# Exponentials by key tile and two or four heads, with other filling products, DMA queues, PSUM banks and order of the maxima

### Which function is being tuned?

```python
# x: (4, 1024, 128)
def mix(x, Wq, bq, Wk, bk, Wv, bv, Wo, bo):        # 16 heads of 8
    q = exp(-0.5 * square(x @ Wq + bq)); k = exp(-0.5 * square(x @ Wk + bk)); v = x @ Wv + bv
    return (sum_per_head(q * k) * v) @ Wo + bo
def attention(h, wq, wk, wv, wo, bo):              # causal, 16 heads of 8
    scores = where(later_key, -inf, q_heads @ k_heads.T)
    return (softmax(scores / sqrt(8)) @ v_heads) @ wo + bo
def moe(h, gate_w, w1, w2, w3):                    # 8 experts, hidden size 256, the best 2 weighted
    out_e = (silu(h @ w1[e]) * (h @ w2[e])) @ w3[e]     # for all experts, all rows
    return sum(weight[e] * out_e)
x = x + mix(layernorm(x))
y = layernorm(x)
y = y + attention(layernorm(y) * s1 + t1, ...)
y = y + moe(layernorm(y) * s2 + t2, ...)
out = x + y
```

### What does the change do?

An exponential unit was one head over a pair of key tiles: two products of up to 256 columns into one bank, one product of the mask with 128 columns, one activation; 96 units. It is now one key tile with two heads (256 or 192 queries) or four heads (128 or 64 queries), one product of up to 512 columns and one mask product on the causal tiles; 80 units. The `up` of the first half have one bank for the first eight and three banks after the maxima. The late single products get a bank of their own, `down` 3 to 7 another. The order of the early maxima, the priority of the first stage's chunks and the number, length and end of filling products differ. The query rows go out from ScalarE's queue, the key operand's row of ones goes by one DMA, the values' operand is 9 instead of 32 wide and isn't cleared, and the clearing of the query operand is spread over three engines.

```diff
-WARM_UP = 16
-FILLED = 0.8
-FILL_FIRST = 25.0
+WARM_UP = 8
+FILLED = 0.7
+FILLER = 2 * P
+FILL_FIRST, CHUNK_FIRST = 25.0, 3.0
+EASE = 0.3
-MAXIMA = [(c, t, i, 0) for t in range(TH) for c in range(NG) for i in HEAD_ORDER] + \
+EARLY_MAXIMA = [(c + a, t) for c in range(0, NG, 2) for t in range(TH) for a in range(2)]
+MAXIMA = [(c, t, i, 0) for c, t in EARLY_MAXIMA for i in HEAD_ORDER] + \
     [(c, t, i, at) for c in range(NG, NCTX) for t in range(TH, TQ) for at in (0, BANK) for i in HEAD_ORDER]
+EXPS = [(m, s, i, n) for m, (c, j) in enumerate(PAIRS) for s in range(2)
+        for n in [min(HG, BANK // tile_of(c, j + s)[1])] for i in range(0, HG, n)]
+MANY_UPS = 8
+UP_BANKS = (7, 0, 1)
+TAIL_BANK = 4
+MISC_DOWNS = 3
+def bank_of(kind, n):
+    if kind == "down":
+        return MISC_BANK if n < MISC_DOWNS else LATE_DOWN_BANK if n < EXPERTS else None
+    if kind in ("turn_att", "project", "turn_z", "gate") and n == 1:
+        return TAIL_BANK
+    return MISC_BANK if kind in RELEASED else None
+def up_before(u):
+    return u - 1 if u <= MANY_UPS else max(u - 3, MANY_UPS - 1)
...
-    for n in range(NC):
-        pool("clears", n, 0.9)
-    for n in range(4):
-        pool("zero_queries", n, 0.95 * SHARE / 2)
-    for n in range(NG):
-        act("keys_set", n, 1.05, *if_(n == 0, ("consts", 0)))
+    pool("zero_queries", 0, 1.75)
+    dve("zero_queries", 1, 4.0)
+    act("keys_set", 0, 3.3)
+    act("zero_queries", 2, 1.8)
+    act("zero_queries", 3, 1.8)
...
-            ... key=lambda x: -far[x[1]] - FILL_FIRST * (x[1][0] in fill)))
+            ... key=lambda x: -far[x[1]] - (x[1][0] in fill) * (FILL_FIRST - CHUNK_FIRST * x[1][1])))
...
-    filled, clock, values = [], 4.0, 0
+    filled, clock, values = [], 6.3, 0
     for u in order["pe"]:
-        if u == ("up", 0):
-            values = None
+        if u == ("exponents", 0):
+            clock = math.inf
...
-        vop = sb("vop", [P, NT, HEADS, 32])
+        vop = sb("vop", [P, NT, HEADS, HD + 1])
...
                 def keys_set(_):
-                    a.mul(kop[:, g, :].bitcast(F32R), power[:, 0:1].to_broadcast([P, SEQ]), 2.0)
+                    a.mul(kparts[:, 2, :].bitcast(F32R), power[:, 0:1].to_broadcast([P, SEQ]), 2.0)
+                # on SyncE: sp.dma_start(kop[MAX_ROW::4, :, :], kparts[:, 2, :])
...
                 def exponential(e):
-                    a.activation(probs_of(m)[:, i, 0:WIDTH[m]], exp_b[e % EXP_BANKS][:, 0:WIDTH[m]], ACT.Exp, scale=SCALE)\
+                    a.activation(probs_of(m)[:, i:i + n, at:at + w],
+                                 exp_b[e % EXP_BANKS][:, 0:n * w].rearrange("p (i q) -> p i q", i=n), ACT.Exp, scale=SCALE)\
...
                 def exponents(e):
-                    at = 0
-                    for jj in (j, j + 1):
-                        first, w = tile_of(c, jj)
-                        last = t_.matmul(exp_b[e % EXP_BANKS][:, at:at + w], keys_of(g, i, slice(jj * P, (jj + 1) * P)),
-                                         queries_of(g, i, slice(h * HALF + first, (h + 1) * HALF)),
-                                         start=jj == j or not CAUSAL[m], stop=not CAUSAL[m])
-                        at += w
+                    to = exp_b[e % EXP_BANKS][:, 0:n * w]
+                    last = t_.matmul(to, kop[:, g, (j + s) * P:(j + s + 1) * P].bitcast(F32R),
+                                     qop[:, g, i:i + n, h * HALF + first:(h + 1) * HALF].bitcast(F32R),
+                                     start=True, stop=not CAUSAL[m])
                     if CAUSAL[m]:
-                        first = tile_of(c, j)[1]
-                        d = exp_b[e % EXP_BANKS][:, 0:2 * first].rearrange("p (s q) -> p s q", s=2)[:, :, 0:BLOCK]
-                        last = t_.matmul(d, identb[:, :], unseen[:, :, :], start=False, stop=True)
+                        last = t_.matmul(to.rearrange("p (i q) -> p i q", i=n)[:, :, 0:BLOCK], identb[:, :],
+                                         unseen[:, 0:n, :], start=False, stop=True)
...
                 def up(u):
-                    if u <= EARLY_UPS:
-                        if u:
-                            pe.wait_ge(sem("gated"), u)
-                    elif u <= EARLY_UPS + 2:
-                        pe.wait_ge(sem("maximum"), len(MAXIMA))
+                    elif u < EARLY_UPS + 3:
+                        if u == MANY_UPS + 1:
+                            pe.wait_ge(sem("maximum"), len(MAXIMA))
+                        pe.wait_ge(sem("gated"), up_before(u) + 1)
```

More of the change, by code:

```diff
@@ L93, in unit @@
         units[kind, n] = (engine, busy, busy + lag, after)
-        chain.setdefault(kind, []).append(n)
+        chain.setdefault((engine, kind), []).append(n)
     def pe(kind, n, busy, *after):
@@ L111, in work_order @@
     if_ = lambda test, *names: names if test else ()
-    pool("consts", 0, 2.6)
-    for n in range(NC):
-        pool("clears", n, 0.9)
-    pool("ones", 0, 0.8, ("clears", NC - 1))
-    for n in range(4):
-        pool("zero_queries", n, 0.95 * SHARE / 2)
-    for n in range(NG):
-        act("keys_set", n, 1.05, *if_(n == 0, ("consts", 0)))
+    pool("consts", 0, 2.9)
+    pool("ones", 0, 0.8)
+    pool("zero_queries", 0, 1.75)
[3 more added lines that the diff above has]
+    act("zero_queries", 3, 1.8)
     for c in range(NC):
@@ L151, in work_order @@
         act("k_heads", c, 0.27, ("k", c))
-        act("v_out", c, 0.27, ("v", c), *if_(c == 0, ("ones", 0)))
+        act("v_out", c, 0.27, ("v", c), )
         dve("q_rests", c, 0.62, ("q_heads", c), *if_(c, ("q_rows", c - 1)))
@@ L179, in work_order @@
         act("max_heads", c, 0.35, ("turn_max", c), *if_(c >= 2, ("max_rows", c - 2)))
-        dve("max_rows", c, 0.35, ("max_heads", c), *if_(c >= 2, ("max_placed", c - 2)))
+        dve("max_rows", c, 0.4, ("max_heads", c), *if_(c >= 2, ("max_placed", c - 2)))
         sp("max_placed", c, 0.45, 2.2, ("max_rows", c))
+    for e, (m, s, i, n) in enumerate(EXPS):
+        c, j = PAIRS[m]
+        w = n * tile_of(c, j + s)[1]
+        pe("exponents", e, 0.05 + w / 2300 + (0.03 + n * BLOCK / 2000 if CAUSAL[m] else 0.0), ("max_placed", c),
+           (("x1", NC - 1), ("turned1", NC - 1))[e] if e < EXP_BANKS else ("exponential", e - EXP_BANKS))
+        act("exponential", e, 0.08 + w / 1200, ("exponents", e), *if_(m >= NB, ("context", m - NB)))
     for m, (c, j) in enumerate(PAIRS):
         widths = tile_of(c, j)[1], tile_of(c, j + 1)[1]
[L184 to L191, removed]
+        pe("context", m, 0.3 + HG * sum(w / 2250 for w in widths), ("exponential", LAST_EXP[m]),
+           *if_(m == 0, ("k_rests", NC - 1), ("v_out", NC - 1), ("ones", 0)),
            *if_(c and m and PAIRS[m - 1][0] != c, ("context_out", c - 1)))
@@ L242, in work_order @@
         sp("stored", t, 0.45, 2.0, ("combine", EXPERTS * (t // TH) + EXPERTS - 1))
-    released = {"turn_max": "max_rows", "turn_context": "attended", "turn_att": "att_turned", "project": "z",
-                "turn_z": "z_turned", "gate": "logits", "down": "combine"}
     shape = {"scores": "rows", "exponents": "rows"} if SHARE < 4 else {}
     before = {u: [(kind, ns[i - 1])] if (i := ns.index(n)) else []
-              for kind, ns in chain.items() for n in ns for u in [(kind, n)]}
+              for (_, kind), ns in chain.items() for n in ns for u in [(kind, n)]}
     follow = {u: [] for u in units}
@@ L278, in begin @@
         at = max(ready[u], free.get(units[u][0], 0.0))
-        if u[0] in released and not (u[0] == "down" and u[1] >= EXPERTS) and misc:
-            out = released[misc[0]], misc[1]
+        held = misc.get(bank_of(*u))
+        if held:
+            out = RELEASED[held[0]], held[1]
             if out not in start:
@@ L295, in work_order @@
             first = min(at for at, _ in some)
-            chosen.append(min(((at, u) for at, u in some if at <= first + 0.05), key=lambda x: -far[x[1]] - FILL_FIRST * (x[1][0] in fill)))
+            chosen.append(min(((at, u) for at, u in some if at <= first + 0.05), key=lambda x: -far[x[1]] - (x[1][0] in fill) * (FILL_FIRST - CHUNK_FIRST * x[1][1])))
         at, u = min(chosen, key=lambda x: x[0])
@@ L303, in work_order @@
             mode = shape.get(u[0], "full")
-            if u[0] in released and not (u[0] == "down" and u[1] >= EXPERTS):
-                misc = u
-                misc_order.append(u)
+            if bank_of(*u):
+                misc[bank_of(*u)] = u
+                misc_order[bank_of(*u)].append(u)
         for f, wait in follow[u]:
@@ L315, in work_order @@
     assert len(start) == len(units)
-    filled, clock, values = [], 4.0, 0
+    filled, clock, values = [], 6.3, 0
     for u in order["pe"]:
-        if u == ("up", 0):
-            values = None
-        if values is not None and FILLED and start[u] - clock > 0.1 and (
-                values == 0 or start["v_out", values - 1] + units["v_out", values - 1][2] < clock):
-            filled.append(("filler", (values, max(1, int((start[u] - clock) * FILLED / 0.22)))))
```

(70 more changed lines are left out.)

117 lines of the change are left out of this document (61 added, 56 removed).

### What did one profiled run look like?

The page is one execution under the profiler, slowest core; times in us unless marked ns, Lnnn a source line. Parts: engine busy times, 40 slices in busy tenths (PEclk is TensorE's granted clock), DMA queues, the critical chain, the costliest instruction groups (busy, mean ns, idle before and its releaser), DMA issues.

```text
span 177.2 us, 3886 instructions; the slowest of 8 cores (173.0 to 177.2 us)
## 1 busy us (share of the span) xinstructions
PE 161.8 (91%) x1306; PEld 125.1 (71%) x1306; DVE 115.6 (65%) x425; ACT 93.6 (53%) x231; POOL 58.2 (33%) x88
## 2 busy tenths in 40 slices
PE   7989799699969999999999999999998657999993
PEld 2446587575437878888676977788867547999992
DVE  2846868798967677789978789722212255658553
ACT  0775399333235656758458757866963303432330
POOL 7988911199999100000102220331203014300000
PEclk9999999999996999999999999999999955599999
DMA  4829903533431000000000000000000000001001
GB/s 105 235 89 275 333 28 119 164 105 110 116 94 33 2 9 0 11 0 2 11 2 0 4 7 0 6 7 0 2 4 0 4 0 0 0 0 33 2 0 30
DMA packets 7395, 8.61 MB, mean 49 GB/s; under 512 B 848, under 2 KB 6736, under 8 KB 6992
## 3 DMA queue, kind: packets, MB, share of 16 engines
q1 hardware_dynamic: 7088, 7.34, 13.6%
q10 hardware_dynamic: 288, 1.03, 2.2%
HBM read 4.70 MB, written 0.26 MB: 28 GB/s over the span
## 4 chain that ended last, share of the span: by engine, by line
PE 78%; DVE 7%; ACT 5%; issue 4%; DMA 4%; DVEq 0%; ACTq 0%
PE ps L1287 13%; PE ps L1198 13%; PE ps L1165 12%; PE ps L1224 10%; PE ps L1309 10%; PE ps L1070 4%; PE ps L1208 3%; DMA xs<-x 2%; ACT kop L922 2%; DVE unread L751 2%; PE ps L1127 2%; DMA qop<-maxrows 1%; PE ps L1100 1%; PE ps L1087 1%; PE ps L1107 1%
## 5 line engine op out<-in xcount | busy, mean ns | idle before, releaser
L1006 ACT ACTIVATE probs<-ps 128x448 f32<-128x448 f32 (+2 forms) x96 | 44.2, 491 | 17.3 <-PE ps L1208 13.9
L751 DVE CUSTOM_DVE_ANT_0 unread<-ps,hidden_s 128x512 bf16<-128x512 f32 (+1 forms) x64 | 37.7, 617 | 9.8 <-PE ps L1165 9.7
L1165 PE MATMUL ps<-kop,qop 128*128 128x512 f32 (+1 forms) x96 | 37.1, 432 | 2.4 <-issue 2.1
L1198 PE MATMUL ps<-qop,kop 128*128 128x256 f32 (+1 forms) x192 | 36.8, 290 | 1.8 <-DMA qop<-maxrows 1.6
L1198 PEld LDWEIGHTS ps<-qop,kop 128*128 128x128 f32 x192 | 30.4, 194 | 8.7 <-issue 3.2
L629 POOL TENSOR_TENSOR w_s<-shared 128x256 f32<-128x256 f32 x16 | 11.8, 740 | 50.0 <-PE ps L1309 31.9
L1165 PEld LDWEIGHTS ps<-kop,qop 128*128 128x128 f32 x96 | 17.5, 196 | 6.9 <-DVE rowmax L751 3.3
L1309 PE MATMUL ps<-w_s 128*128 128x128 f32 x128 | 19.7, 305 | 1.9 <-DVE shared L788 1.0
L1287 PE MATMUL ps<-h_head,w_head 128*128 128x256 f32 x64 | 20.5, 320 | 1.0 <-DVE shared L879 0.6
L1224 PE MATMUL ps<-probs,vop 128*32 128x256 f32 (+3 forms) x384 | 20.6, 332 | 0.0
L751 DVE CUSTOM_DVE_ANT_0 unread<-ps,hidden_s,first_max 128x256 bf16<-128x256 f32 (+1 forms) x32 | 18.5, 609 | 2.6 <-PE ps L1165 2.4
(11 more groups left out here) (129 smaller groups left out, 260.4 us busy)
## 6 DMA issues: line engine op xcount, KB each, us to landing
w_s<-w SPq DMA_DIRECT2D x3, 1024.0 KB, 10.5
kop<-kparts SPq DMA_DIRECT2D x12, 128.0 KB, 2.1
qop<-qparts SPq DMA_DIRECT2D x16, 64.0 KB, 2.0
hidden_s<-later_params ACTq DMA_DIRECT2D x1, 678.0 KB, 4.7
xs<-x SPq DMA_DIRECT2D x4, 128.0 KB, 4.2
mix_s<-mix_params ACTq DMA_DIRECT2D x1, 323.5 KB, 4.4
yo<-shared SPq DMA_DIRECT2D x4, 64.0 KB, 2.1
xyo<-shared SPq DMA_DIRECT2D x4, 64.0 KB, 2.0
```

The costliest lines, as they stand in the source:

```text
L751: v.tensor_tensor_reduce(out=unread[n % 2][:, 0:end - at], in0=max_b[n % MAX_BANKS][:, 0:end - at], in1=hidden[:, SEQ - W * (t + 1) + at:S ...
L1006: a.activation(probs_of(m)[:, i, 0:WIDTH[m]], exp_b[e % EXP_BANKS][:, 0:WIDTH[m]], ACT.Exp, scale=SCALE)\
L1165: t_.matmul(max_b[n % MAX_BANKS][:, 0:end - at], queries_of(g, i, slice(t * P, (t + 1) * P)), keys_of(g, i, slice(at, end)), start=True, s ...
L1198: last = t_.matmul(exp_b[e % EXP_BANKS][:, at:at + w], keys_of(g, i, slice(jj * P, (jj + 1) * P)), queries_of(g, i, slice(h * HALF + first ...
```

### What were the times without the change?

| | before |
|---|---|
| time, median of 3 runs | 180.65 us (178.86 to 181.0) |
| time of the profiled execution | 178.98 us |
| its span on the slowest core (core 1) | 177.2 us |
| spans of the eight cores | 173.0 to 177.2 us |
| granted TensorE clock, core 1 / others | 0.952 / 0.98 to 1.0 |
| TensorE busy | 161.8 us, 91% |
| VectorE, ScalarE, GpSimd busy | 115.6, 93.6, 58.2 us |

### Faster or slower?

Faster: a run takes 6.8% less time than it did.

| | before | changed |
|---|---|---|
| median time | 180.45 us (178.86 to 181.0, 4 runs) | 167.37 us (166.84 to 167.57, 4 runs) |
| ratio | | 0.932, 95% interval 0.928 to 0.937 |
| profiled execution, span of its slowest core | 178.98, 177.2 us (core 1) | 167.18, 165.4 us (core 4) |
| spans of the eight cores | 173.0 to 177.2 us | 161.9 to 165.4 us |

The change saves 13.1 us (6.8%). A few executions had the cores of one die longer at a lower clock; ratios leave these out, and such a trace is compared by its other four cores alone. The page of the changed kernel: busy time per engine, then 40 slices of 4.1 us (busy tenths; `PEclk` is TensorE's granted clock).

A forecast was written before the change was run, and what follows sets the result against it. TensorE was taken to bound the kernel through most of it (78% of the chain of waits); gains of 1 + 2.5 + 2 + 1.5 = 7 us off 180.65 gave 173.6 us, range 168 to 179 us.

The forecast's parts named there:

- Start: First stage: ScalarE's 3.89 us key operand fill mostly leaves the chain, GpSimd loses its clears; 1 us counted as gain.
- Before the first exponent: First context's maxima need eight fewer maxima ahead (2.6 us), query rows leave SyncE's queue; 2.5 us counted as gain.
- both first steps: The steps Start and Before the first exponent, counted at 1 us and 2.5 us of gain.
- Middle: Exponential units: thirty-two pairs of 128- and 64-column products lose fixed costs, 16 fewer exponentials relieve ScalarE; 2 us counted.
- Tail: After the last context: three banks move the last early gate products into the busy stretch before; 1.5 us counted.
- The low clock: TensorE's granted clock of 0.57 near the end, cited for the tail's gain and feared to last into the late experts.
- The way to the other side: Late experts: TensorE idles at low clock, 8 us more eat the gain and 3 beyond, 184 us; slower 0.08.

### Why was the prediction right in direction and too small?

The main cause of the measured outcome (180.45 to 167.37 us) is the banks, and they work only together with the rest. The changed scheduler also adds a margin of 0.3 us to four steps of an early gate unit in its table; with this margin at 0 the changed kernel took 167.9 us, and with the old banks put back as well 177.5, a loss of 9.6. The exponential units put back alone took 172.1 us (4.7 lost), the first stage put back alone 173.5 us (6.1 lost). These losses add up to more than the gain, so the parts need each other: the banks put into the kernel before gave only 2.8 us, and the units and the first stage without the banks 3.0 (177.5 us, margin at 0). Smaller differences of the scheduler's table, kept in every run, were not tried.

The prediction said 173.6 us, with 168 to 179 as its range and 7 us as the sum. The direction and most kinds of gain were right; the time lies 0.6 us below the range. It started from 180.65 us, of which the measured ratio of 0.932 makes 168.4. The gain was nearly twice the sum.

**Start, 1 us by the shorter fill of the key operand and fewer clears.** It came on most cores and was lost on the slowest. By the medians of the eight cores the second chunk's first products start at 13.2 us for 14.4. On the slowest cores' chains they start at 14.87 us now and 14.58 before. The fill left the chain there too, and the input and VectorE are the limit close behind, as said; but with the shorter warm-up TensorE then waits 3.2 us for the first normalised rows, and its clock is granted at half over the next products (0.50 from 8 to 14 us). TensorE's start on the slowest core of the changed kernel (start us, us, tiles, count, idle before):

```profile
1.06 3.35 PE L1093 MATMUL ps<-still 128*128 128x512 bf16 x8 [1.06 <-DVE still L653]
4.25 0.71 PE L1102 MATMUL ps<-still 128*128 128x256 bf16 x5
8.18 0.69 PE L1111 MATMUL ps<-ident,shared 128*128 128x128 f32 x2 [3.23 <-DVE shared L688]
...
9.52 1.10 PE L1120 MATMUL ps<-shared,mix_s 128*128 128x256 f32 x2
...
14.70 0.59 PE L1120 MATMUL ps<-shared,mix_s 128*128 128x256 f32 x2
```

Two products of 256 columns take 0.85 us on the chain of waits at 11 us and 0.43 at 15 us.

**Before the first exponent, 2.5 us by the order of the maxima and the query rows' queue.** The sum of both first steps was 3.5 us; the first exponent came 2.3 us earlier, and with the first stage put back it came 2.5 us later again: the right kind, and two thirds of the size. The first score product came 4.3 us earlier in the medians (28.8 for 33.1), so 2 us of the lead are lost again before the first exponent. One price that the prediction left out lies there: ScalarE issues the query rows in its own order of work. On the changed kernel's timeline:

```profile
24.02 3.99 ACTq L951 DMA_DIRECT2D qop<-qparts  x4
...
32.72 2.56 ACTq L951 DMA_DIRECT2D qop<-qparts  x4
35.37 0.56 ACT L984 ACTIVATE shared<-ps,mix_s 128x256 f32<-128x256 f32 x1 [4.03 <-PE ps L1149]
```

ScalarE is taken for 2.6 to 4.0 us by four issues that the scheduler's table has at 0.3 us, and 5.4% of the chain is ScalarE issuing DMAs. The kernel with the whole old first stage issues them on SyncE and is slower; whether this move pays was not tried by itself. The Trainium skill, Trainium Kernel Development and Optimization, Key Constraints, says that issuing from several engines saves only the sequencer's issue time, because all transfers run on the same 16 DMA engines. The trace agrees in so far as the transfers took no less (2.4 us from ScalarE's queue for 2.0 from SyncE's, the pages' medians).

What the prediction left out is that the first stage's edit is worth 6.1 us in all; by the spans' medians 3.2 of 5.7 us are lost after the first exponent. Why so much of it lies there stays open.

**Middle, 2 us from short products.** The kind of gain was right, the size was not: it counted only the 32 narrow pairs by their columns. With the units put back 4.7 us were lost; on the four cores compared, 3.6 of them between the first and the last exponent. There are 128 fewer products (80 and 48 of the mask for 192 and 64), and the weight loads of the exponent products fell from 30.4 to 14.9 us. A load of 128x128 takes 0.19 us, longer than 128 columns at the rate of the wide products (0.06 us, an estimate from 0.12 us for 256); that such loads are what the short products cost is a reading of the rows and was not tried by itself, nor was the relief of ScalarE by 16 fewer exponentials. Units of the changed kernel on the causal tiles:

```profile
99.17 0.40 PE L1235 MATMUL ps<-qop,kop 128*128 128x512 f32 x1
99.41 0.23 PE L1242 MATMUL ps<-unseen,identb 128*128 128x128 bf16 x1
99.45 0.42 PE L1235 MATMUL ps<-qop,kop 128*128 128x384 f32 x1
```

Product and mask, 640 columns, take 0.28 us from start to start, 0.27 of it columns at 2.4 GHz. A narrow unit of the kernel before had 320 columns with its mask, 0.13 us by columns, and by the whole timeline the next product started 0.18 us after it (87.67 for 87.49).

By the Trainium skill, TensorE: Matmul & The Clock Gate, Wait — 56ns, not 53.3ns?, products follow each other in columns divided by 2.4 GHz plus 2.5 ns; for 256 columns that is 109 ns, an estimate by this formula. The gate products of the changed kernel, each with its own load, stand 0.11 to 0.12 us apart, so in the wide products the trace agrees.

**Tail, 1.5 us, since with three banks the last gate units "move into the busy stretch before".** This is the step that failed, in direction and in size: they move the other way, and the time from the last exponent to the end fell by 4.7 us in the cores' median. Before, a gate unit held its bank for 2.4 us when nothing else was in the way (slowest core, the first product of two units in a row):

```profile
134.58 0.36 PE L1287 MATMUL ps<-h_head,w_head 128*128 128x256 f32 x1
...
136.97 0.39 PE L1287 MATMUL ps<-h_head,w_head 128*128 128x256 f32 x1 [0.60 <-DVE shared L879]
```

So the units had to be spread between the exponentials: on core 0 the last eight of the first half start from 119.2 to 145.4 us, and only four gate and three down units were left when the exponentials were over. With three banks the last eight start from 124.9 to 135.3 us; six gate and five down units are left (eight and six without the margin), the last exponent comes at 127.7 us instead of 134.1, and that work fills the chain through attention, layer norm and gating, where TensorE had little else: on core 0, at full clock in both kernels, it was busy 5.80 us from 140 to 150 us before and 9.42 now. With the margin at 0, the old banks put back bring the last exponent from 124.1 to 131.3 us and four gate and four down units in front of it, 6.4 us of TensorE by 0.7 and 0.9 us a unit (an estimate). The gate units' bank put back alone (margin 0) gives 131.9 us for the last exponent and loses 5.2 us; the banks of the single and down products give 4.4 us more. That these do it because a down unit no longer waits for a transpose or projection to leave the shared bank is a reading of the program, not tried.

**The low clock.** The prediction counted 0.57 of the clock from 140 to 150 us among its reasons for the tail, and had more of it as a risk. It was part of the cost before on one core only: core 1, the slowest, had 0.57 there, the seven others 1.00; all eight have 1.00 in the changed kernel. It is the smaller part. In the kernel before core 0 had the full clock throughout by the record (mean 1.000) and a span of 173.0 us, core 1 had 0.952 and 177.2 us; all cores of the changed kernel end between 161.9 and 165.4. So on the slowest core the clock is at most some 4 us of about 12 (an estimate from these two cores), and core 0 became 9.3 us shorter (163.7) with no low clock to lose. The mean clock is not higher in the changed kernel, 0.958 to 0.990 over its cores, for its low stretches lie in the first stage. In the loss of 9.6 us by the old banks it has a part too: with them the clock fell to 0.55 on the slowest core from 140 to 150 us; but core 7, at a mean of 0.98 both times, ended at 170.4 us with the old banks and at 164.3 with the new ones. The two levels are those of the Trainium skill, TensorE: Matmul & The Clock Gate, What's actually happening, half rate and full. The trace agrees: gate products stand 0.21 us apart in the low stretch of the kernel before and 0.12 at full clock.

**The way to the other side** (less expert work left for the tail, so TensorE idles and the clock falls, 184 us) is a real mechanism of this kernel, with the sign turned: it is what the old banks do. All banks of before in the changed kernel gave 181.0 us with the scheduler's margin and 177.5 without. Its price was added loosely: 8 us lost against a gain of 7 would give 181.6 us and not 184.

### What carries over to other kernels?

- Ask of a buffer's round trip not only how long its owner waits, but what order it forces on others. A unit that needs 0.7 us of TensorE but 2.4 us of its bank has to be spread ahead of the end, and its work is then missing as filling for the chain of short dependent steps there; more banks pay by letting it wait.
- Parts that give about 3 us each alone (here the banks on one side, the units and the first stage on the other) can give 13 together: judge a part by undoing it in the final kernel as well as by adding it to the old one. And with a list scheduler, margins in its table are part of the experiment: 0.3 us on four steps cost 3.5 us once the banks were the old ones, and next to nothing with the new ones.
- Look at every core before naming a cause: the low clock of the slowest core was missing on seven others, and the gain at the start was there on most cores and not on the slowest.
- Moving DMA issues to a compute engine needs the issue time as its price in the model, read from a trace, not the transfer's.

### What did the runs show of the hardware that was not expected?

- Four DMA issues of 64 KB on ScalarE's queue take it 2.6 to 4.0 us; the same four on SyncE took 2.6 us in the kernel before. An issue is 0.6 us and more on either.
- The recorded clock is not to be trusted over the first microseconds. It says 1.00 from the start on all cores of both kernels, but the first eight products, of 512 columns, start 0.42 us apart on core 1 of the changed kernel, which is 1.2 GHz.
- A warm-up of 8 products and five fillers of 256 columns, followed by a wait for the first rows, was not enough. On core 4 the fillers ran at the full rate (five in 0.71 us), TensorE then waited 3.2 us, and the clock was granted at 0.50 from 8 to 14 us. On core 1 the fillers still took 1.27 us and the products stood at half rate until 10.3 us, with a recorded clock of 1.00; its first exponent came 3.5 us earlier all the same (48.6 for 52.1). Before, on core 1, the 15 fillers of 512 columns behind 16 products followed each other in 0.22 us, the full rate, and the first stage's products found it so.
